# A fused token, scan and attention block on 8 cores: where the gate z and its Silu are made, one tap, one result transfer

## The chip, the cores and the metric

The kernel runs on all 8 cores of one Trainium2 chip. Each core takes two of the 16 images with their texts and works alone; no core waits for another. The metric is the device time of the slowest core in microseconds. Engines are named as in the profile: PE is TensorE (PEld its weight loads), DVE is VectorE, ACT is ScalarE, POOL is GpSimd, SP is SyncE, which here only issues transfers.

## The reference, cut to what matters

```python
h = concat([tokens(x), txt], axis=1)            # 16 x 114 x 192
h = h + mamba(layernorm(h))                     # two directions, 16 states
h = h + experts(layernorm(h))                   # three heads, gated top 2 of 3

def one_direction(xz, ...):
    xin, z = xz[:, :384], xz[:, 384:]
    xc = silu(causal_depthwise_conv(xin, conv_w, conv_b))     # 4 taps
    x_dbl = einsum('bdl,cd->bcl', xc, x_proj_w)               # dt_r, B, C
    dt = softplus(einsum('brl,dr->bdl', dt_r, dt_w) + dt_b)
    for t: h = h * exp(dt * A) + dt * B * u ; y = sum(h * C)
    return (y + u * D) * silu(z)
```

The gate `silu(z)` is the same for both directions, and z is a product of the normalised h with half of in_proj. It is needed only when the sums y of both directions are complete.

## The kernel before, in words

Each core holds 2 batches (B) of 114 tokens (T), NT = 228 columns. The inner width of 384 is three blocks of 128 partitions (DK). Ahead of the scans stand: tokens, centring, the variance and `rstd` (Ln and Exp of ACT), in_proj (L974), the normalised `xin` (DVE, L601), the convolution of direction 0 (blocks 0 and 1 as taps on DVE, L613, whose first tap for block 1 is made by ACT at L447; block 2 as four matmuls with diagonal weights), the Silus of the three blocks (ACT, L458 and L461), x_proj (PE, reads the three blocks in the order 2, 0, 1), a copy of its rows (DVE, L621), dt_proj (PE), and the softplus by Abs, Exp and Ln (ACT, L413 to L417) with corrections on DVE.

The scans are 24 blocks m, 12 of direction 0 and then 12 of direction 1, each of 2 units k (a unit is 4 states of one batch and one block of 128 channels). For a block m: ACT makes 4 exponentials `dA` (L408); PE makes the inputs dt*B*u by matmuls with a diagonal of B, in two halves, `inputs_first(m)` one block ahead and `inputs_second(m)`; DVE scans (L670); POOL multiplies by C (`weigh`, L355); PE turns and adds the products into the sums Y, two blocks later (`add_block(m - 2)`). Between the blocks stand single steps at places set by hand in five tables: `PE_AT`, `ACT_AT`, `DVE_AT`, `POOL_AT` (where POOL spreads the B diagonals of direction 1, L341) and `SPREAD0`. So direction 1's convolution, x_proj, dt_proj and softplus run in blocks 5 to 12 of direction 0 and 1; this stretch is the change of direction. Every engine has one queue in program order, and the order between engines is by semaphores.

`keep_warm` and `stay_warm` issue matmuls of zeros whose results nobody reads: `FILL` in blocks 1 and 2, `LOOP_FILL` in blocks 9 to 12 (128 columns each), `END_FILL` and `LAST_FILL` in the tail (512 columns each).

The gate: PE makes `token_variance` (L976, sums over channels that lie with tokens on partitions, into bank TURN) and `gate_proj(b)` (L978 and L983, into bank Y[b], which the sums need later); ACT makes `rstdT` (L438, L440) and then Silu(z * rstdT) into `zT` (L452), one batch on either side of the Silus of the convolution. Silu needs its own table: a table is loaded ahead of them (L444) and the one for Exp and Ln again behind (L463).

```python
def gate_silu(b):
    ac.wait_ge(s["rstdT"], 1)
    ac.wait_ge(s["zp"], b + 1)
    ac.activation(zT[:, b, :], gate_bank(b), ACT.Silu, scale=rstdT[:, b:b + 1]).then_inc(s["zs"], 1)
```

In the tail DVE multiplies the sums by `zT` (L719), PE turns them back and makes out_proj, then come the second layernorm and the experts. ACT copies batch 0 of the result (L574), DVE the two halves of batch 1 (L826), and SP issues one transfer for batch 0 (L283) and two for batch 1 (L286).

## Time and profile before

| what | us |
|---|---|
| median of 3 runs | 115.88 |
| the runs | 115.76, 115.88, 122.34 |
| the profiled execution | 115.39 |
| its span, slowest core (4) | 113.6 |
| spans of all cores | 111.7 to 113.6 |
| busy in the span: PE, DVE, ACT, POOL | 101.8, 78.1, 70.3, 65.3 |

The span is the time from the first to the last instruction of the core, and all times of the rows below count from its start. The profiled execution's own time is 1.8 us above its span, which is what lies around it. Busy shares are averages over stages; the timeline and the waits tell what holds a stage. A wait for several semaphores is put down to the one that the profile saw last. The granted clock of TensorE is given as a share of full speed, 2.4 GHz.

### The profile page before, as it was taken

The numbers are of one execution on the slowest core, as the hardware profiler recorded it, in microseconds if no ns is written. First come the engines' busy times: TensorE is split into PE (matmuls) and PEld (weight loads), VectorE is DVE, ScalarE is ACT, GpSimd is POOL, SyncE is SP. The second block draws the span as 40 slices with busy tenths as digits, with TensorE's granted clock in tenths as the row PEclk, the third lists the DMA queues.
The fourth block names the chain that finished last, engine by engine and source line by source line (L and its number), as shares of the span: only waits on it lengthen the run. The fifth ranks groups of instructions, "written<-read, shape, count | busy, mean of one in ns | idle before, by whom it ended". The sixth has DMA issues, their size and how long they took to land.

```text
span 113.6 us, 1976 instructions; the slowest of 8 cores (111.7 to 113.6 us)
## 1 busy us (share of the span) xinstructions
PE 101.8 (90%) x699; PEld 71.6 (63%) x699; DVE 78.1 (69%) x136; ACT 70.3 (62%) x179; POOL 65.3 (57%) x62
## 2 busy tenths in 40 slices
PE   5998999769899999999899999999999889999940
PEld 2376876455447666777675657676767677758730
DVE  0003176689996985699999998889888932679410
ACT  4000458979499998899995999998000013948510
POOL 8400940530299999796656999998989900400000
PEclk9999999999999999999999999999999999999997
DMA  3989930038500000288200000000000000000010
GB/s 97 207 217 263 202 71 24 19 117 324 220 6 0 0 6 5 54 180 339 85 6 3 0 0 0 0 6 0 0 0 0 0 6 0 3 3 0 0 40 22
DMA packets 3626, 7.16 MB, mean 63 GB/s; under 512 B 1552, under 2 KB 2483, under 8 KB 3360
## 3 DMA queue, kind: packets, MB, share of 16 engines
q1 hardware_dynamic: 3616, 7.04, 22.3%
q8 instruction: 5, 0.08, 0.3%
q14 instruction: 5, 0.04, 0.1%
HBM read 6.83 MB, written 0.20 MB: 62 GB/s over the span
## 4 chain that ended last, share of the span: by engine, by line
PE 70%; DVE 11%; ACT 6%; issue 5%; POOL 3%; DVEq 0%; POOLq 0%; ACTq 0%
PE ps L831 68%; DVE hs L670 6%; POOL hc L355 3%; ACT dA L408 2%; DVE dt L702 1%; ACT spl L417 1%; ACT spe L415 1%; DVE spr L695 1%; ACT spe L413 1%; PE ps L1134 1%; DVE zT L719 0%; DVE dtu L706 0%; POOL warm L295 0%; PE ps L1063 0%; DVE spr L774 0%
## 5 line engine op out<-in xcount | busy, mean ns | idle before, releaser
L670 DVE TENSOR_TENSOR_SCAN hs<-dA,ps 128x456 f32<-128x456 f32 x48 | 49.9, 1087 | 6.4 <-ACT dA L408 4.3
L355 POOL TENSOR_TENSOR hc<-hs,cbc 128x912 f32<-128x912 f32 (+1 forms) x26 | 46.5, 1801 | 6.7 <-DVE dtu L706 3.1
L408 ACT ACTIVATE dA<-dt,negA 128x226 f32<-128x226 f32 x96 | 37.3, 475 | 1.9 <-DVE dt L702 1.3
L831 PE MATMUL ps<-D,early 57*128 57x228 f32 x192 | 28.8, 394 | 2.1 <-DVE hs L670 1.1
L831 PE MATMUL ps<-c,hc 128*114 128x128 f32 x192 | 25.9, 278 | 0.7 <-POOL hc L355 0.7
L831 PEld LDWEIGHTS ps<-c,hc 128*114 128x114 f32 x192 | 20.4, 135 | 6.6 <-issue 4.0
L831 PEld LDWEIGHTS ps<-D,early 57*128 57x128 f32 x192 | 15.0, 185 | 11.4 <-issue 5.0
L831 PE MATMUL ps<-warm 128*128 128x128 bf16 (+1 forms) x57 | 11.1, 339 | 1.3 <-POOL warm L295 1.3
L341 POOL TENSOR_TENSOR D<-eye,bT 128x456 f32<-128x456 f32 x8 | 7.7, 967 | 7.9 <-DVE dtu L657 6.2
L831 PEld LDWEIGHTS ps<-warm 128*128 128x128 bf16 x57 | 4.6, 108 | 6.3 <-issue 4.7
L524 ACT ACTIVATE zs<-ps 128x342 f32<-128x342 f32 x1 | 0.5, 457 | 12.6 <-PE ps L1063 12.6
L316 POOL TENSOR_TENSOR D<-c 128x512 f32<-128x512 f32 x3 | 3.1, 1036 | 7.1 <-DMA c<-in_c 7.1
L435 ACT ACTIVATE sq<-cenA 96x228 f32<-96x228 f32 x2 | 0.8, 394 | 9.3 <-DVE cenA L595 9.3
L582 DVE TENSOR_TENSOR hT<-c 96x4 f32<-96x4 f32 x1 | 0.2, 161 | 8.6 <-DMA c<-in_c 8.6
L831 PE MATMUL ps<-xin,D 128*128 128x228 f32 (+3 forms) x24 | 5.8, 362 | 0.0
L383 POOL TENSOR_TENSOR xnO<-cenA,rstd 96x456 f32<-96x456 f32 x1 | 1.1, 1148 | 6.5 <-ACT rstd L393 6.5
L831 PEld LDWEIGHTS ps<-xin,D 128*128 128x128 f32 x24 | 4.2, 190 | 0.9 <-issue 0.6
L613 DVE SCALAR_TENSOR_TENSOR xc<-xin,c,xc 128x226 f32<-128x226 f32 (+2 forms) x6 | 2.5, 450 | 1.7 <-ACT xc L447 1.6
L831 PE MATMUL ps<-cenA,wqk 96*128 96x228 f32 (+2 forms) x16 | 3.7, 362 | 0.0
L831 PE MATMUL ps<-rows,wdt 13*128 13x228 f32 x12 | 3.1, 373 | 0.6 <-DVE rows L621 0.6
L831 PE MATMUL ps<-win,cenA 96*114 96x384 f32 x8 | 3.0, 494 | 0.0
L730 DVE TENSOR_TENSOR tap<-ps,rstd 32x228 f32<-32x228 f32 (+2 forms) x3 | 1.2, 386 | 2.6 <-ACT rstd L393 2.1
(164 smaller groups left out, 130.7 us busy)
## 6 DMA issues: line engine op xcount, KB each, us to landing
cbc<-c_rows SPq DMA_DIRECT2D x2, 1368.0 KB, 8.9
cbc<-c_rows SPq DMA_DIRECT2D x2, 456.0 KB, 5.0
early<-in_wtok SPq DMA_DIRECT2D x2, 288.0 KB, 4.8
win<-in_win SPq DMA_DIRECT2D x2, 288.0 KB, 7.6
wqk<-in_wqk SPq DMA_DIRECT2D x1, 312.0 KB
wout<-in_wout SPq DMA_DIRECT2D x1, 288.0 KB, 7.3
c<-in_c SPq DMA_DIRECT2D x1, 262.0 KB, 7.1
early<-in_pat SPq DMA_DIRECT2D x1, 216.0 KB, 2.9
```

Source lines behind the costliest of these rows:

```text
L316: gp.tensor_tensor(dst, ident.rearrange("p (o n) -> p o n", o=1).to_broadcast([128, n, 128]), src.rearrange("p (a o) -> p a o", o=1).to_br ...
L341: gp.tensor_tensor(diag_b(d)[:, q], eye[:].rearrange("p (x y c) -> p x y c", x=1, y=1) .to_broadcast([128, B, STATES, HALF]), b_cols[:, :, ...
L355: gp.tensor_tensor(o.rearrange("p (b n t) -> p b n t", b=n, t=T), x.rearrange("p (b n t) -> p b n t", b=n, t=T), c, ALU.mult).then_inc(s[" ...
L408: ac.activation(dst[:, n, :, lo:hi], bt(dt[:, d, i, :])[:, :, lo:hi], ACT.Exp, scale=negA[:, d, i, q * STATES + n:q * STATES + n + 1]).the ...
L413: ac.activation(spe[:, i, :], bank(DT_BANK[i]), ACT.Abs).then_inc(s["xabs"], 1)
L415: ac.activation(spe[:, i, :], spe[:, i, :], ACT.Exp, scale=-1.0).then_inc(s["xexp"], 1)
L417: ac.activation(spl[:, i, :], spe[:, i, :], ACT.Ln, bias=one[:]).then_inc(s["xlog"], 1)
L613: ve.scalar_tensor_tensor(y, bt(xin[:, i, :])[:, :, 0:T - k], cw[:, 0, i, 3 - k:4 - k], y, ALU.mult, ALU.add).then_inc(s["conv"], 1)
L670: ve.tensor_tensor_scan(o, a, b_, 0.0, op0=ALU.mult, op1=ALU.add).then_inc(s["hs"], 1)
L695: ve.scalar_tensor_tensor(flat(spr[:]), flat(spw[:]), -1.0, flat(spr[:]), ALU.add, ALU.subtract)\
L730: ve.tensor_tensor(scaled[p0:p1, j, :], ps[p0:p1, PROJ[j], 0:NT], r[p0:p1, :], ALU.mult)\
L831: return pe.matmul(o, w, x, start=start, stop=stop, **kw)
```

## The change

The gate's matmuls, its `rstdT` and its scaling go from ahead of the scans into the change of direction: `token_variance` in block 8 (bank PREP), `gate_proj` of batch 0 in block 9 and of batch 1 in block 11, both into bank TURN, each read by ACT with a Copy scaled by `rstdT` into `zT` (blocks 11 and 15), Ln and Exp of `rstdT` in block 9. One Silu over both batches follows behind the last exponential, with a table load on either side. The turned inputs of direction 1 all use bank PREP. Ahead of the scans ACT makes unit 1's first tap before the load of the Silu table. The warm matmuls are fewer: 1 for 2 in block 1, 2 for 5 in the tail, 6 for 33 in the loop. POOL spreads its first two diagonals of direction 1 behind blocks 5 and 6 in place of 6 and 7. The first addition no longer waits for the gate. ACT issues batch 0's result itself.

```diff
@@ -46,15 +46,15 @@
 
 
 
-PE_AT = {'x_proj': 5, 'dt_proj': 6, 'dt_last': 7, 'dtu': (10, 11, 12), 'skip': (15, 20)}
-ACT_AT = {'silu': 5, 'rows': 6, 'first': 7, 'exp': 8, 'log': 9, 'turned': (11, 13, 14), 'dx': (11, 15), 'woutc': 15}
+PE_AT = {'var': 8, 'gate': (9, 11), 'x_proj': 5, 'dt_proj': 6, 'dt_last': 7, 'dtu': (10, 11, 12), 'skip': (15, 20)}
+ACT_AT = {'var': 9, 'gate': (11, 15), 'silu': 5, 'rows': 6, 'first': 7, 'exp': 8, 'log': 9, 'turned': (11, 13, 14), 'dx': (11, 15), 'woutc': 15}
 DVE_AT = {'s1': (15, 16), 's2': 17, 'dt': (19, 21, 23)}
-POOL_AT = (6, 7, 11, 15)
+POOL_AT = (5, 6, 11, 15)
 SPREAD0 = (0, 2, 4)
-FILL = {1: 2, 2: 1}
-LAST_FILL = 5
+FILL = {1: 1, 2: 1}
+LAST_FILL = 2
 END_FILL = (1, 1)
-LOOP_FILL = {9: 12, 10: 8, 11: 9, 12: 4}
+LOOP_FILL = {11: 6, 12: 0}
 CONV_PE = 2
 XC_ORDER = (2, 0, 1)
 CONV_POOL = 2
@@ -212,7 +212,7 @@
 
         def gate_bank(b):
 
-            return bank(Y[b], T, DI)
+            return bank(TURN, T, DI)
 
         BACK = (0, 3)
 
@@ -222,7 +222,7 @@
 
         def turned_bank(i):
 
-            return bank((PREP, TURN)[i % 2], 128, B * 128, 256 * (i // 2))
+            return bank(PREP, 128, B * 128, 256 * (i % 2))
 
         def scaled_input(d, i):
 
@@ -247,7 +247,7 @@
                  "c_out c_in0 c_in1 c_in2 c_in3 negA0 negA bt bT0 bT1 D0 D1 turn dT0 dT1 dT2 dTd dx skip "
                  "attz dtp xabs xexp xlog w s1 s2 dtv dtuv bu bu_half dA hs hc hc_last ysum ysum_last yg0 yg1 ygT back0 back1 zp zs "
                  "opc cenO sqO varO rstdO xnO qke g1e glp gm1 gm2 gex wmean woutc small vp q0 sc mx "
-                 "pe_ pn ptp pte mix fin0 fin1 outd scaled proj").split()
+                 "pe_ pn ptp pte mix zc fin0 fin1 outd scaled proj").split()
         s = {n: ctx.enter_context(nc.semaphore("s_" + n)) for n in names}
         block = ctx.enter_context(nc.Block())
 
@@ -279,8 +279,6 @@
                     sp.dma_start(cbc[:, d, n0:n1, :],
                                  c_rows[d:d + 1, n0:n1, :].to_broadcast([128, n1 - n0, NT]))\
                       .then_inc(s["c_in%d" % (2 * d + k)], 16)
-            sp.wait_ge(s["fin0"], 1)
-            sp.dma_start(out[:, :, 0:T], fin[:, :, 0:T]).then_inc(s["outd"], 16)
             for m in range(CK):
                 sp.wait_ge(s["fin1"], m + 1)
                 sp.dma_start(out[:, m, T:2 * T], fin[:, m, T:2 * T]).then_inc(s["outd"], 16)
@@ -434,24 +432,14 @@
                 ac.wait_ge(s["cenA"], m + 1)
                 ac.activation(sq[:, m, :], cenA[0:CP, m, :], ACT.Square).then_inc(s["sqA"], 1)
             inverse_root("A", bank(7))
-            ac.wait_ge(s["varT"], 1)
-            ac.activation(rstdT[:], bank(TURN, T, B), ACT.Ln, bias=eps[0:T]).then_inc(s["lnT"], 1)
-            ac.wait_ge(s["lnT"], 1)
-            ac.activation(rstdT[:], rstdT[:], ACT.Exp, scale=-0.5).then_inc(s["rstdT"], 1)
             ac.wait_ge(s["ld_128"], 16)
             ac.activation(negA[:].rearrange("p d i n -> p (d i n)"), alog, ACT.Exp).then_inc(s["negA0"], 1)
-
-            ac.preload_act_table(ACT.Silu)
 
             ac.wait_ge(s["xinc"], 2)
             ac.activation(xc[:, 0, 1, :], xin[:, 1, :], ACT.Identity, bias=cb[:, 0, 1:2], scale=cw[:, 0, 1, 3:4])\
               .then_inc(s["conv01"], 1)
-            def gate_silu(b):
-                ac.wait_ge(s["rstdT"], 1)
-                ac.wait_ge(s["zp"], b + 1)
-                ac.activation(zT[:, b, :], gate_bank(b), ACT.Silu, scale=rstdT[:, b:b + 1]).then_inc(s["zs"], 1)
-
-            gate_silu(0)
+            ac.preload_act_table(ACT.Silu)
+
             for i in XC_ORDER:
                 if i == CONV_PE:
                     ac.wait_ge(s["conv2"], 1)
@@ -459,7 +447,6 @@
                 else:
                     ac.wait_ge(s["conv"], taps_done(3, i))
                     ac.activation(xc[:, 0, i, :], xc[:, 0, i, :], ACT.Silu).then_inc(s["xcs"], 1)
-            gate_silu(1)
             ac.preload_act_table_set(SETS)
 
             softplus0(0)
@@ -511,11 +498,26 @@
                     for k in range(DK):
                         ac.activation(woutc[:, k, :, 0:CP], wout[:, k, :].rearrange("p (m c) -> p m c", c=CP),
                                       ACT.Identity, bias=wmean[:, 1, k:k + 1]).then_inc(s["woutc"], 1)
+                if m == ACT_AT["var"]:
+                    ac.wait_ge(s["varT"], 1)
+                    ac.activation(rstdT[:], bank(PREP, T, B), ACT.Ln, bias=eps[0:T]).then_inc(s["lnT"], 1)
+                    ac.wait_ge(s["lnT"], 1)
+                    ac.activation(rstdT[:], rstdT[:], ACT.Exp, scale=-0.5).then_inc(s["rstdT"], 1)
+                if m in ACT_AT["gate"]:
+                    b = ACT_AT["gate"].index(m)
+                    ac.wait_ge(s["rstdT"], 1)
+                    ac.wait_ge(s["zp"], b + 1)
+                    ac.activation(zT[:, b, :], gate_bank(b), ACT.Copy, scale=rstdT[:, b:b + 1]).then_inc(s["zc"], 1)
                 if m in ACT_AT["turned"]:
 
                     i = ACT_AT["turned"].index(m)
                     ac.wait_ge(s["turn"], DK + i + 1)
                     ac.activation(dtuT[:, 1, i, :], turned_bank(i), ACT.Copy).then_inc(s["dTd"], 1)
+            ac.preload_act_table(ACT.Silu)
+            ac.wait_ge(s["zc"], B)
+            ac.activation(flat(zT[:]), flat(zT[:]), ACT.Silu).then_inc(s["zs"], 1)
+            ac.preload_act_table_set(SETS)
+
             def turned_back(x):
 
                 return x.rearrange("p i (b t) -> p i b t", t=T)
@@ -573,6 +575,8 @@
             ac.wait_ge(s["mix"], CK)
             ac.activation(fin[:, :, 0:T], bank(MIX[0][0][0], CP, CK * T).rearrange("p (m t) -> p m t", t=T), ACT.Copy)\
               .then_inc(s["fin0"], 1)
+            ac.wait_ge(s["fin0"], 1)
+            ac.dma_start(out[:, :, 0:T], fin[:, :, 0:T]).then_inc(s["outd"], 16)
 
         @block.vector
         def _(ve):
@@ -713,7 +717,7 @@
                 c = cbc[:, 1, NS - STATES:NS, T:2 * T]
                 ve.tensor_tensor(slot(hc, k).rearrange("p (n t) -> p n t", t=T),
                                  slot(hs, k).rearrange("p (n t) -> p n t", t=T), c, ALU.mult).then_inc(s["hc_last"], 1)
-            ve.wait_ge(s["zs"], B)
+            ve.wait_ge(s["zs"], 1)
             for b in range(B):
                 ve.wait_ge(s["ysum_last"], b + 1)
                 ve.tensor_tensor(zT[:, b, :], bank(Y[b], T, DI), zT[:, b, :], ALU.mult).then_inc(s["ygT"], 1)
@@ -866,7 +870,7 @@
 
                 for b in range(B):
                     for c in range(CK):
-                        last = mm(bank(TURN, T, 1, b), sq[:, c, b * T:(b + 1) * T], avg[:, 0:1], c == 0, c == CK - 1)
+                        last = mm(bank(PREP, T, 1, b), sq[:, c, b * T:(b + 1) * T], avg[:, 0:1], c == 0, c == CK - 1)
                 last.then_inc(s["varT"], 1)
 
             def keep_warm(n, bk):
@@ -937,8 +941,6 @@
             def add_block(m):
 
                 pe.wait_ge(s["hc"], m + 1)
-                if m == 0:
-                    pe.wait_ge(s["zs"], B)
                 add(2 * m)
                 add(2 * m + 1).then_inc(s["ysum"], 1)
 
@@ -971,21 +973,15 @@
             variance("A", 7)
             for i in range(1, DK):
                 in_proj(i, bank(i), cenA).then_inc(s["inp"], 1)
-            token_variance()
-            pe.wait_ge(s["ld_winz"], 16)
-            gate_proj(0)
             pe.wait_ge(s["diagc0"], 1)
             pe.wait_ge(s["xinc"], CONV_PE + 1)
             conv(0, CONV_PE, 3, 0, 0).then_inc(s["conv2"], 1)
-            pe.wait_ge(s["lnA"], 1)
-            gate_proj(1)
             pe.wait_ge(s["ld_128"], 16)
             x_proj(0, 3)
             pe.wait_ge(s["ld_wdt"], 16)
             pe.wait_ge(s["rows0"], 1)
             for i in range(DK):
                 dt_proj(0, i, bank(DT_BANK[i]))
-            pe.wait_ge(s["rstdT"], 1)
             turn_b(0)
             pe.wait_ge(s["diagc1"], CONV_POOL)
             conv(1, 0, PREP, 0, 4).then_inc(s["cv1"], 1)
@@ -1024,11 +1020,22 @@
                 if m == PE_AT["dt_last"]:
                     pe.wait_ge(s["bT1"], 1)
                     dt_proj(1, 2, bank(TURN))
+                if m == PE_AT["var"]:
+                    pe.wait_ge(s["s1"], DK + 1)
+                    token_variance()
+                for b in range(B):
+                    if m == PE_AT["gate"][b]:
+                        if b == 0:
+                            pe.wait_ge(s["ld_winz"], 16)
+                            pe.wait_ge(s["s1"], DK + 2)
+                        else:
+                            pe.wait_ge(s["zc"], b)
+                        gate_proj(b)
                 if m in PE_AT["dtu"]:
 
                     i = PE_AT["dtu"].index(m)
                     if i == 0:
-                        pe.wait_ge(s["s1"], DK + 2)
+                        pe.wait_ge(s["lnT"], 1)
                     if i == 2:
                         pe.wait_ge(s["dTd"], 1)
                     pe.wait_ge(s["dtuv"], DK + i + 1)
```

The order on PE ahead of the scans. `win,cenA 128x228` is in_proj, `avg,sq` the token variance, `win,cenA 114x384` the gate, `xin,D` the convolution's block 2, `xc,c` x_proj, `rows,wdt` dt_proj. Before:

```order
L831 MATMUL ps<-cenA,win 128x228 x4
L831 MATMUL ps<-avg,sq 114x1 x4
L831 MATMUL ps<-win,cenA 114x384 x2
L831 MATMUL ps<-xin,D 128x228
L831 MATMUL ps<-xin,D 128x2x113
L831 MATMUL ps<-xin,D 128x2x112
L831 MATMUL ps<-xin,D 128x2x111
L831 MATMUL ps<-win,cenA 114x384 x2
L831 MATMUL ps<-xc,c 44x228 x3
L831 MATMUL ps<-rows,wdt 128x228 x3
```

And now:

```order
L835 MATMUL ps<-cenA,win 128x228 x4
L835 MATMUL ps<-xin,D 128x228
L835 MATMUL ps<-xin,D 128x2x113
L835 MATMUL ps<-xin,D 128x2x112
L835 MATMUL ps<-xin,D 128x2x111
L835 MATMUL ps<-xc,c 44x228 x3
L835 MATMUL ps<-rows,wdt 128x228 x3
```

The variance and both gates have left the stretch between in_proj and x_proj.

PE in the change of direction, from the second half of block 9's inputs (`D,early`) on; `c,hc` are the additions, `c,dtu` the turned inputs of direction 1. Before:

```order
L831 MATMUL ps<-D,early 128x4x57 x2
L831 MATMUL ps<-warm 128x128 x12
L831 MATMUL ps<-D,early 128x4x57 x2
L831 MATMUL ps<-c,hc 114x128 x8
L831 MATMUL ps<-D,early 128x4x57 x2
L831 MATMUL ps<-warm 128x128 x8
L831 MATMUL ps<-D,early 128x4x57 x2
L1036 MATMUL ps<-c,dtu 128x128 x2
L831 MATMUL ps<-c,hc 114x128 x8
L831 MATMUL ps<-D,early 128x4x57 x2
L831 MATMUL ps<-warm 128x128 x9
```

And now, from the variance of block 8 on:

```order
L835 MATMUL ps<-avg,sq 114x1 x4
L835 MATMUL ps<-c,hc 114x128 x8
L835 MATMUL ps<-D,early 128x4x57 x4
L835 MATMUL ps<-win,cenA 114x384 x2
L835 MATMUL ps<-c,hc 114x128 x8
L835 MATMUL ps<-D,early 128x4x57 x4
L1043 MATMUL ps<-c,dtu 128x128 x2
L835 MATMUL ps<-c,hc 114x128 x8
L835 MATMUL ps<-D,early 128x4x57 x2
L835 MATMUL ps<-warm 128x128 x6
L835 MATMUL ps<-D,early 128x4x57 x2
L835 MATMUL ps<-win,cenA 114x384 x2
```

The warm matmuls of blocks 9, 10 and 12 have gone, and the two gates stand behind the first half of the inputs of blocks 10 and 12, ahead of an addition and of the next second half.

ACT ahead of the scans: `rstdT` is the token norm, `xc<-xin,c` the tap, `zT` the gate. Before:

```order
L393 ACTIVATE rstd<-rstd 128x228
L438 ACTIVATE rstdT<-ps,eps 114x2
L440 ACTIVATE rstdT<-rstdT 114x2
L442 ACTIVATE negA<-c 128x96
L444 ACT_TABLE_LOAD
L447 ACTIVATE xc<-xin,c 128x228
L452 ACTIVATE zT<-ps,rstdT 114x384
L458 ACTIVATE xc<-ps,c 128x228
L461 ACTIVATE xc<-xc 128x228 x2
L452 ACTIVATE zT<-ps,rstdT 114x384
L463 ACT_TABLE_LOAD
```

And now:

```order
L391 ACTIVATE rstd<-rstd 128x228
L436 ACTIVATE negA<-c 128x96
L439 ACTIVATE xc<-xin,c 128x228
L441 ACT_TABLE_LOAD
L446 ACTIVATE xc<-ps,c 128x228
L449 ACTIVATE xc<-xc 128x228 x2
L450 ACT_TABLE_LOAD
```

The tap stands ahead of the load, and between the two loads only the convolution's Silus are left.

## Rows read from the trace of the kernel before

**Rows 1.** The page, part 4: the chain that ended last, by engine.

```profile
PE 70%; DVE 11%; ACT 6%; issue 5%; POOL 3%; DVEq 0%; POOLq 0%; ACTq 0%
```

**Rows 2.** Timeline of PE, 13 to 23: start, us, engine, line, out<-in, count, [idle before].

```profile
14.54 0.87 PE L831 MATMUL ps<-avg,sq 96*114 96x1 f32 x8
...
16.63 1.69 PE L831 MATMUL ps<-xin,D 128*128 128x228 f32 x8
18.15 1.45 PE L831 MATMUL ps<-win,cenA 96*114 96x384 f32 x4
19.54 1.35 PE L831 MATMUL ps<-xc,c 128*44 128x228 f32 x6
21.46 0.81 PE L831 MATMUL ps<-rows,wdt 13*128 13x228 f32 x3 [0.57 <-DVE rows L621]
```

**Rows 3.** Timeline of ACT, 13 to 23.

```profile
13.68 0.39 ACT L393 ACTIVATE rstd<-rstd 128x228 f32<-128x228 f32 x1
...
16.13 1.28 ACT L444 ACT_TABLE_LOAD   x1
17.43 0.58 ACT L447 ACTIVATE xc<-xin,c 128x228 f32<-128x228 f32 x1
...
19.73 0.39 ACT L461 ACTIVATE xc<-xc 128x228 f32<-128x228 f32 x1 [0.46 <-DVE xc L613]
...
22.12 0.36 ACT L413 ACTIVATE spe<-ps 128x228 f32<-128x228 f32 x1 [0.22 <-PE ps L831]
```

**Rows 4.** Timeline of DVE, 13 to 23.

```profile
14.11 1.03 DVE L601 TENSOR_TENSOR xin<-ps,rstd 128x228 f32<-128x228 f32 x3 [2.42 <-ACT rstd L393]
...
15.48 0.94 DVE L613 SCALAR_TENSOR_TENSOR xc<-xin,c,xc 128x226 f32<-128x226 f32 x2
18.04 1.66 DVE L613 SCALAR_TENSOR_TENSOR xc<-xin,c,xc 128x226 f32<-128x226 f32 x4 [1.62 <-ACT xc L447]
```

**Rows 5.** Windows, 24 to 26: length; busy of PE, PEld, DVE, ACT, POOL; PEclk, DMA.

```profile
24.00:26.00 2.00, 1.05 (x8) 0.69 (x6) 1.82 (x6) 1.43 (x5) 0.28 (x1) 1.00 0.60 202
```

**Rows 6.** Timeline, 28 to 32: the fill of block 1 and ACT behind it.

```profile
30.41 0.61 PE L831 MATMUL ps<-warm 128*128 128x512 bf16 x2
...
31.27 0.38 ACT L474 ACTIVATE early<-ps 128x256 f32<-128x256 f32 x1 [1.57 <-PE ps L896]
```

**Rows 7.** Groups by form, PE: the fills of the loop; busy, mean ns, idle.

```profile
L831 PE MATMUL ps<-warm 128*128 128x128 bf16 x33 | 2.5, 220 | 0.0
```

**Rows 8.** Timeline of PE, 50 to 68: second half of block 12's inputs; addition of block 12.

```profile
60.14 0.66 PE L831 MATMUL ps<-D,early 57*128 57x228 f32 x4
...
66.95 1.09 PE L831 MATMUL ps<-c,hc 128*114 128x128 f32 x8 [0.18 <-POOL hc L355]
```

**Rows 9.** Timeline, 50 to 94: scans 24 to 27, products of blocks 12 to 14, scans from 32.

```profile
61.76 4.30 DVE L670 TENSOR_TENSOR_SCAN hs<-dA,ps 128x456 f32<-128x456 f32 x4
...
64.92 5.85 POOL L355 TENSOR_TENSOR hc<-hs,cbc 128x912 f32<-128x912 f32 x3
...
71.44 4.09 DVE L670 TENSOR_TENSOR_SCAN hs<-dA,ps 128x456 f32<-128x456 f32 x4 [0.62 <-ACT dA L408]
```

**Rows 10.** ACT: timeline of its last exponentials, and the group that follows them.

```profile
66.88 12.08 ACT L408 ACTIVATE dA<-dt,negA 128x226 f32<-128x226 f32 x32
...
L524 ACT ACTIVATE zs<-ps 128x342 f32<-128x342 f32 x1 | 0.5, 457 | 12.6 <-PE ps L1063 12.6
```

**Rows 11.** The end: timeline, and the issues by kind (KB each, us to landing).

```profile
105.12 0.52 DVE L810 TENSOR_TENSOR prob<-prob,rscl 114x342 f32<-114x342 f32 x1
...
108.83 0.62 SPq L283 DMA_DIRECT2D out<-hT  x1
108.83 0.66 DVE L826 COPY hT<-ps 96x114 f32<-96x114 f32 x2 [1.15 <-PE ps L831]
109.49 1.06 SPq L286 DMA_DIRECT2D out<-hT  x2
...
out<-hT SPq DMA_DIRECT2D x2, 42.8 KB, 3.1
```

## The prediction, made before the changed kernel ran

> **What bounds the kernel now.** I read the chain of waits first: 70% of the span is TensorE, 11% VectorE, 6% ScalarE [rows 1]. That is a share over stages, so I went on to the timeline, stage by stage, to see which wait ends last where the edits lie. The reader is to see four places.
>
> Ahead of the scans, TensorE works without a gap from 14.54 us on: token variance, gate batch 0, convolution, gate batch 1, and only at 19.54 x_proj of the first direction, which ends at 20.89 (19.54 + 1.35); the copy of its rows and dt_proj (21.46) follow, and everything later hangs on them [rows 2]. ScalarE meanwhile loads the Silu table at 16.13 and makes unit 1's first tap only behind it, at 17.43 [rows 3]; VectorE stands 1.62 us for that tap [rows 4].
>
> In the change of direction (about 49 to 64 us) VectorE and GpSimd hold each other up by turns and TensorE has room, which 33 small warm matmuls fill, 2.5 us in all [rows 7]. Behind it TensorE is the bound again, with GpSimd close: at 66.95 an addition waits for the product that GpSimd began at 64.92 [rows 8, 9]. At the end SyncE issues three result transfers one after another [rows 11].
>
> **The prologue.** Gone from TensorE ahead of x_proj are the token variance (0.87 us busy) and eight gate matmuls: the two batches take 19.54 - 18.15 = 1.4 us each from start to start, and with the variance 14.54 to 16.63 and 18.15 to 19.54, 3.5 us in all [rows 2]. The whole of it is not won, because the Silus of the convolution come next. I work them out. ScalarE ends rstd at 14.07, makes the small negA, and the tap once xin 1 is there (about 14.8: two thirds of the 1.03 us that begin at 14.11 [rows 4]), so 14.85 to 15.43; table load to 16.71 [rows 3]. VectorE's six taps now follow each other: 15.48 + 0.94 + 1.66 = 18.1, and up to 0.1 more if the now missing pause hid a delay; I take 18.2. The last Silu is 0.39: 18.6. The last third of x_proj starts 0.15 later and takes 1.35/3 = 0.45 and 0.1 to drain, so it ends at 19.3 instead of 20.89: **-1.6 us**. The cover: TensorE has ended the convolution at 15.2 + 1.7 = 16.9 and two thirds of x_proj by then. What is late next is ScalarE's load back: 18.6 + 1.28 = 19.9; the first dt_proj result comes at 22.12 - 1.6 = 20.5, so the load stays hidden by 0.6 us. Bounds: -1.1, if a third of that chain is longer than read, to -1.75, if VectorE's whole 1.62 us and a little queueing vanish.
>
> Everything from the copy of the rows on (dt, B, the diagonals, the C rows' transfers) waits for x_proj and moves with it. A table load in this trace costs 1.28 us, and the next ACTIVATE starts 0.02 us behind it (16.13 + 1.28 = 17.41, then 17.43) [rows 3]. So I keep the load at 1.28 and the 1.6 whole. Here a rule of the Trainium skill speaks against the change: "ScalarE: Activation LUTs", section "What ACT_TABLE_LOAD costs", puts a drain of 1.38 us on top of each load, 2.66 us a switch. An estimate by that page: the load back would end at 21.3, 0.8 us behind the dt_proj result, and the prologue would bring 0.8. The trace shows no such drain, and the measurement decides.
>
> **The fill of block 1.** Two 512-column fills took 0.61 us ahead of a transposition, for which ScalarE stood 1.57 us and TensorE after it [rows 6]. One fewer: **-0.2** (0 to -0.3).
>
> **The change of direction.** New on TensorE is that same 3.5 us, eight matmuls of one column and eight for the gate [rows 2]. Gone are 27 of 33 warm matmuls, 27/33 of 2.5 = 2.05 us busy [rows 7]. TensorE has 1.5 us more to do. I followed it block by block against VectorE's old times. Variance in block 8: TensorE waits for the first s1 of direction 1, and behind the wait stand an addition and the inputs of block 9, which VectorE needs 1 us later; no loss. Gate 0 in block 9: inputs of block 10 come at about the time that scan 20 wants them; 0 to 0.1. Block 11: 6 fills remain, the first half of block 12's inputs starts where it did, then gate 1 (1.4 us, waiting for ScalarE's copy of gate 0, which should be there a microsecond before) puts the second half at 60.14 + 1.4 = 61.5 [rows 8], ready at 62.1, where scan 24 began at 61.76 [rows 9]: 0.35 late, 0.5 for scan 26. GpSimd, whose product at 64.92 held TensorE till 66.95, then absorbs part. I carry **+0.35**. Bounds: -0.15, if GpSimd's diagonal, which no longer runs beside VectorE's s2, gives that back; +1.5 if all the extra work is paid.
>
> ScalarE there gets an Ln and an Exp of two columns, each shorter than the 0.39 of 228 columns [rows 3], and two copies of 384 columns, by the same row at most 0.39 x 384/228 = 0.66 us. Of the 32 exponentials that start at 66.88 (12.08 us, so 0.38 each) the first four are done by 68.4 [rows 10], while the scans that want them start at 71.44 [rows 9]; the view names ScalarE as what they waited for, but by the order of the code it must have been the inputs from TensorE, which came behind a skip term. So 3 us of cover for the second copy: 0, at worst +0.7. The turned inputs share one bank now, with a wait for the first's copy that stood there before: 0. GpSimd makes two diagonals one block sooner, and waits for bT if it is early: 0.
>
> **Behind the scans.** Two table loads and one Silu of 768 elements, 2 x 1.28 + at most 0.39 x 768/228 = 3.9 us, lie in ScalarE's idle 12.6 us [rows 3, 10]. With that cover gone it would be +3.9; there is 8.7 us more of it than is needed. Three fewer fills (LAST_FILL): the transposition of batch 0 starts up to 0.4 us earlier, but that of batch 1 waits for weights ready at 105.12 + 0.52 = 105.64 and everything behind it is queued [rows 11]: 0, at best -0.1.
>
> **The result.** SyncE issues batch 0 at 108.83, and so the first of batch 1 at 109.49, the second at 109.49 + 0.53 = 110.02, though VectorE's first copy is there at about 109.1 (half of 0.66 from 108.83, less the gap between the two) [rows 11]. With batch 0 on ScalarE's queue the second starts at 109.15 + 0.53 = 109.68: **-0.35**. A DMA issued by ScalarE is not in this trace. By the nearest row batch 0 lands 3.1 us after issue, 1.2 us ahead of the last; a slower queue costs nothing until then. Bounds -0.5 to +0.5.
>
> **The sum.** -1.6 - 0.2 + 0.35 - 0.35 = -1.8. The profiled execution took 115.39 us (span 113.6 and 1.8 around it), so 113.6; the median of the runs shown is 115.88, 0.5 above, so I forecast **114.1 us**, 1.6% faster. A measurement here tells about 2% (2.3 us) from no change.
>
> **Rivals.**
> A, all the gate's work is paid. For it: TensorE is 70% of the chain, and the second direction has no slack to win time back. Against: 33 fills fitted in there, so TensorE was not last in those blocks. -1.6 - 0.2 - 0.35 + 1.5 = -0.65: 115.2 us. Chance 0.16.
> B, the change of direction absorbs everything, and the taps, the fill and the outputs reach their better ends: -1.75 - 0.3 - 0.15 - 0.5 = -2.7, 113.2 us. For it: the blocks there are paced by VectorE and GpSimd. Chance 0.24 for gains over 2.3 us.
> C, the clock falls. With the gate gone TensorE has from 16.9 to about 20 us only x_proj and dt_proj, with three gaps of 0.3 to 0.6 us. If the granted clock falls from 2.4 to 1.2 GHz there, every matmul on the chain doubles until it rises. From 1.8 us of TensorE work at the lower clock the kernel is slower than before; with 5 us of it, 115.88 - 1.8 + 5 = 119.1. Against: from 24 to 26 us TensorE was busy 1.05 of 2.00 us and the clock stayed at 1.00, full speed [rows 5]. Chance 0.05.
> The Trainium skill, "TensorE: Matmul & The Clock Gate", section "HAM oscillation — how this bites in real kernels", tells of kernels whose bursts of matmuls stand between waits and start each at the half clock. By that this change, which removes both work and fills, is the wrong way round; the row at 24 us speaks against it as far as it goes.
> D, the load back to the Exp table is not hidden. For it: with the gate's Silus gone it stands right behind the last Silu of the convolution, 0.6 us ahead of what waits for it. If a switch cost a load and as much again (2 x 1.28 = 2.56, the far bound from rows 3), it would end at 18.6 + 2.56 = 21.2, 0.7 behind the dt_proj result; -0.9 - 0.2 + 0.35 - 0.35 = -1.1: 114.8 us. Against: the 0.02 us behind the load of rows 3. Chance, with other reasons for which the prologue falls short by as much, 0.12. The Trainium skill's drain, cited above, would be such a case.
> The forecast itself, gains of 1.3 to 2.3 us: 0.43.
>
> **How the numbers follow.** Faster by over 2% is B, 0.24; slower by over 2% is C, 0.05; the rest, 0.71, is within. The range leaves out C and the far end of B: 113.2 to 115.5.
>
> **What would show it.** Right: x_proj ends 1.6 us sooner; no wait of VectorE for the tap; ScalarE's Abs follows dt_proj and not the load; scan 24 starts 1.6 + 0.2 - 0.35 = 1.45 us sooner than before; the last transfer issues 1.8 us sooner; clock 1.00. Wrong: VectorE waiting for TensorE over a microsecond in blocks 10 to 13 (A), a granted clock under 1 before 30 us (C), an Abs behind the table load (D).

## The result, and the profile after

The changed kernel took 114.68 us (median of 4 runs, 114.23 to 114.85), the kernel before 115.97 beside it: ratio 0.9875, interval 0.9848 to 0.9903. A second session with 5 rounds (`again`) gave 0.9913 (0.9886 to 0.994). So it is faster by 0.9 to 1.3%, 1.0 to 1.45 us; 1.6% was forecast (114.1 us, range 113.2 to 115.5). Slow executions, most of them with one or two cores at a mean clock near 0.94 and a time over 117 us, are left out of every ratio and of every mean below that does not say otherwise, but not of the medians.

The ratio is that of the slowest core, so I look at all cores first. The view lists each core's span and mean granted clock; this is the changed kernel:

```profile
core 0: 112.5 us, clock 1.000
core 1: 112.3 us, clock 0.992
core 2: 110.6 us, clock 1.000
core 3: 112.1 us, clock 0.998
core 4: 112.6 us, clock 0.985
core 5: 111.9 us, clock 0.996
core 6: 111.2 us, clock 1.000
core 7: 113.0 us, clock 0.969
```

The slowest core, 7, is also the one with the lowest clock. Since cores start their work up to 1.2 us apart, I compare stretches between two marks of VectorE within a core, not times from the span's start. This table (worked out from the timelines of all cores) gives before, where the eight cores agree within 0.05 except in the last row, and after.

| stretch, from start to start | before | after, cores at 0.99 or more | after, core 7 |
|---|---|---|---|
| first `xin` to the copy of the rows | 6.82 | 4.97 to 5.26 | 4.98 |
| rows to `bT` | 2.03 | 2.03 | 2.60 |
| `bT` to the first scan | 5.11 | 5.11 | 6.31 |
| first scan to `spr` in block 8 | 21.03 | 20.82 | 20.71 |
| to the last `dtu` of direction 1 | 12.35 | 12.33 | 12.32 |
| to the first product with `zT` | 28.92 | 29.38 | 29.38 |
| to the first copy of the result | 18.46 | 18.46 (18.61 on some) | 18.45 |
| to the span's end, mean of 8 cores | 4.28 | 4.26 (with core 7) | |

**The prologue.** Timelines of PE, ACT and DVE, changed kernel, core 7, up to 20 us; they answer to [rows 2 to 4]:

```profile
15.68 1.76 PE L835 MATMUL ps<-xin,D 128*128 128x228 f32 x8 [0.58 <-DVE xin L605]
18.07 1.38 PE L835 MATMUL ps<-xc,c 128*44 128x228 f32 x6 [0.63 <-ACT xc L446]
20.02 0.81 PE L835 MATMUL ps<-rows,wdt 13*128 13x228 f32 x3 [0.57 <-DVE rows L625]
```

```profile
18.42 0.39 ACT L449 ACTIVATE xc<-xc 128x228 f32<-128x228 f32 x1 [0.21 <-DVE xc L617]
18.83 1.28 ACT L450 ACT_TABLE_LOAD   x1
20.68 0.36 ACT L411 ACTIVATE spe<-ps 128x228 f32<-128x228 f32 x1 [0.56 <-PE ps L835]
```

```profile
14.50 1.03 DVE L605 TENSOR_TENSOR xin<-ps,rstd 128x228 f32<-128x228 f32 x3 [2.42 <-ACT rstd L391]
15.45 0.39 DVE L609 TENSOR_SCALAR xc<-xin,c 128x228 f32<-128x228 f32 x1
15.87 2.52 DVE L617 SCALAR_TENSOR_TENSOR xc<-xin,c,xc 128x226 f32<-128x226 f32 x6
```

x_proj ends at 18.07 + 1.38 = 19.45, which is 4.95 behind the first xin, where it was 20.89 - 14.11 = 6.78 [rows 2, 4]. The six taps stand in one group with no wait. The load back ends at 20.11, and the Abs waits 0.56 us for TensorE, not for the load.

**The clock.** The windows give length, busy time of PE, PEld, DVE, ACT and POOL, then the granted clock. Changed kernel, core 7:

```profile
16.00:18.00 2.00, 1.43 (x8) 1.08 (x6) 1.93 (x6) 1.64 (x3) 0.00 (x0) 1.00 0.10 33
18.00:20.00 2.00, 1.38 (x6) 0.56 (x7) 1.44 (x3) 1.77 (x3) 1.45 (x3) 1.00 0.07 24
20.00:22.00 2.00, 1.98 (x9) 1.38 (x9) 0.90 (x2) 1.37 (x5) 0.22 (x1) 0.68 0.10 24
22.00:24.00 2.00, 2.00 (x6) 1.80 (x7) 1.72 (x7) 1.10 (x3) 0.99 (x1) 0.50 0.04 4
24.00:26.00 2.00, 2.00 (x8) 1.62 (x6) 1.31 (x5) 1.73 (x5) 0.00 (x0) 0.50 0.91 177
26.00:28.00 2.00, 1.91 (x10) 0.81 (x8) 1.74 (x6) 1.79 (x5) 0.00 (x0) 0.62 0.99 327
```

After two windows in which TensorE was busy 1.43 and 1.38 of 2.00, the clock goes to 0.50, its level of 1.2 GHz, till about 27.5 us. Core 2 of the same execution had 1.37 and 1.43 there and kept 1.00. The same convolution (first row of each pair; core 2, then core 7) shows what the lower level costs:

```profile
20.42 1.79 PE L835 MATMUL ps<-xin,D 128*128 128x228 f32 x8
23.17 0.44 PE L900 MATMUL ps<-c,dtu 128*128 128x128 f32 x2 [0.96 <-DVE dtu L661]
```

```profile
21.90 3.37 PE L835 MATMUL ps<-xin,D 128*128 128x228 f32 x8
25.06 0.63 PE L900 MATMUL ps<-c,dtu 128*128 128x128 f32 x2
```

The convolution takes 3.37 for 1.79, and the wait of 0.96 for dtu is gone because TensorE comes too late. The first scan is (2.60 - 2.03) + (6.31 - 5.11) = 1.8 us later than on a core at full clock: nearly the whole gain.

**The change of direction and behind it.** Core 2, at full clock: PE with gate 1, DVE at scan 24, ACT behind the last exponentials. They answer to [rows 8 to 10].

```profile
55.70 0.66 PE L835 MATMUL ps<-D,early 57*128 57x228 f32 x4
56.28 1.55 PE L835 MATMUL ps<-win,cenA 96*114 96x384 f32 x4
...
57.89 1.04 PE L835 MATMUL ps<-c,hc 128*114 128x128 f32 x8
58.85 1.04 PE L835 MATMUL ps<-D,early 57*128 57x228 f32 x8
```

```profile
58.85 0.40 DVE L710 TENSOR_TENSOR dtu<-dt,xc 128x228 f32<-128x228 f32 x1
59.61 4.31 DVE L674 TENSOR_TENSOR_SCAN hs<-dA,ps 128x456 f32<-128x456 f32 x4 [0.36 <-PE ps L835]
```

```profile
76.85 1.28 ACT L516 ACT_TABLE_LOAD   x1
78.15 0.85 ACT L518 ACTIVATE zT<-zT 114x768 f32<-114x768 f32 x1
79.01 1.28 ACT L519 ACT_TABLE_LOAD   x1
89.38 0.46 ACT L526 ACTIVATE zs<-ps 128x342 f32<-128x342 f32 x1 [9.09 <-PE ps L1070]
```

Scan 24 now waits 0.36 us for its inputs, as forecast. On core 0 it starts 46.02 us behind the first xin, where it was 47.65 before (61.76 - 14.11 [rows 9, 4]): 1.6 us sooner, for 1.45 forecast. The two loads and the Silu take 3.44 us, and ScalarE still stands idle for 9.09 behind them.

**The end**, core 7, for [rows 11]:

```profile
109.25 0.69 ACTq L579 DMA_DIRECT2D out<-hT  x1
109.25 0.67 DVE L830 COPY hT<-ps 96x114 f32<-96x114 f32 x2 [1.15 <-PE ps L835]
109.55 0.81 SPq L284 DMA_DIRECT2D out<-hT  x2
```

From the first copy to the end of the last issue it is 109.55 + 0.81 - 109.25 = 1.11 us on every core, where it was 109.49 + 1.06 - 108.83 = 1.72 [rows 11].

### The profile page after: what moved, and what is told of

The parts are those of the page before. It is cut to its first block, busy times and chain, and to the rows that moved or that the text cites. A ratio compares the mean times of both kernels' runs of the same rounds, so it can differ in the third digit from the quotient of the medians.

```text
span 113.0 us, 1917 instructions; the slowest of 8 cores (110.6 to 113.0 us)
## 1 busy us (share of the span) xinstructions
PE 102.7 (91%) x668; PEld 71.8 (64%) x668; DVE 78.0 (69%) x136; ACT 73.7 (65%) x182; POOL 65.3 (58%) x62
## 4 chain that ended last, share of the span: by engine, by line
PE 82%; DVE 9%; issue 3%; ACT 2%; POOL 1%; DVEq 0%; POOLq 0%
PE ps L835 80%; DVE hs L674 3%; POOL hc L353 1%; DVE prob L814 1%; DVE xin L605 1%; PE ps L1043 1%; PE ps L900 1%; DVE nmax L785 1%; DVE zT L723 1%; POOL warm L293 0%; PE ps L1070 0%; PE ps L1141 0%; ACT xc L446 0%; ACT rstd L389 0%; DVE spr L778 0%
## 5 line engine op out<-in xcount | busy, mean ns | idle before, releaser
L835 PE MATMUL ps<-warm 128*128 128x512 bf16 (+1 forms) x26 | 8.7, 474 | 1.3 <-POOL warm L293 1.3
L835 PE MATMUL ps<-xin,D 128*128 128x228 f32 (+3 forms) x24 | 7.8, 463 | 0.6 <-DVE xin L605 0.6
L835 PEld LDWEIGHTS ps<-xin,D 128*128 128x128 f32 x24 | 5.4, 249 | 2.0 <-issue 1.7
L835 PEld LDWEIGHTS ps<-warm 128*128 128x128 bf16 x26 | 2.9, 123 | 5.2 <-issue 3.9
L835 PE MATMUL ps<-rows,wdt 13*128 13x228 f32 x12 | 3.6, 427 | 0.6 <-DVE rows L625 0.6
L835 PE MATMUL ps<-xc,c 128*44 128x228 f32 x12 | 2.7, 362 | 0.6 <-ACT xc L446 0.6
L835 PEld LDWEIGHTS ps<-rows,wdt 13*128 13x128 f32 x12 | 2.2, 204 | 1.3 <-issue 1.3
```

What stands on the lines that cost most here:

```text
L835: return pe.matmul(o, w, x, start=start, stop=stop, **kw)
```

## The experiments

Theories after the result: the gain is the gate's absence from TensorE's prologue, in part taken back by the clock on some cores (T1); against it, that the tap and the queue carry a share, as I had counted (T2), and that what is missing is work paid in the change of direction (T3). "Low cores" below are cores with a mean clock of 0.986 or less. They are counted over the executions that are not left out, so the longest falls are not among them; those are counted apart, as executions with a core under 0.96.

**The changed kernel again** (`again`), unchanged, 5 rounds.

> The changed kernel once more, nothing altered. Theory (the clock of TensorE falls on some cores between about 20 and 28 us, because TensorE stands between the convolution and dt_proj): of the 8 cores some, 1 to 4, show a granted clock under 1 there, and on those the first scan comes 0.5 to 1.8 us later after xin than on the others (12.1 us after the first xin). Rival (the fall in the first profile was a chance event that has nothing to do with the kernel): all 8 cores at 1.00 there. Time about 114.5 to 114.7 by both.

Ratio 0.9913. Over `again` and the first comparison 31 of 72 cores were low, of before 4 of 80. The median core went from 113.7 to 111.9 us, the slowest of each execution only from 114.25 to 113.14 (mean). Typical cores gained 1.8, the slowest 1.1. This fits T1.

**Fills where the gate was** (`fill_gaps`):

```diff
             conv(0, CONV_PE, 3, 0, 0).then_inc(s["conv2"], 1)
+            keep_warm(3, Y[0])
...
             x_proj(0, 3)
+            keep_warm(2, Y[0])
```

> Warm matmuls of 512 columns in the two waits that the gate's matmuls used to cover: three behind the convolution of block 2, two behind x_proj. Theory (idle TensorE lets the clock fall): no core falls between 20 and 28 us, the first scan comes about 12.1 us behind the first xin on all of them (0.1 to 0.2 more if the fills are in x_proj's way), and the time is 0.3 to 0.8 us under the changed kernel's, 113.8 to 114.3. Rival (chance, or power of the chip): as many cores fall as without the fills, and the time is the same or 0.2 above.

Ratio 0.9858 (0.9829 to 0.9886), no low core in 40; one of the six executions had a core at 0.941. Windows of core 2:

```profile
16.00:18.00 2.00, 1.95 (x10) 1.19 (x10) 1.96 (x6) 1.39 (x4) 0.06 (x1) 1.00 0.07 25
18.00:20.00 2.00, 1.96 (x11) 0.80 (x10) 1.18 (x3) 1.57 (x2) 1.62 (x3) 1.00 0.07 24
20.00:22.00 2.00, 2.00 (x13) 1.70 (x12) 1.54 (x8) 1.76 (x5) 0.68 (x1) 1.00 0.10 26
22.00:24.00 2.00, 1.04 (x7) 0.70 (x6) 1.85 (x5) 1.43 (x5) 0.32 (x1) 1.00 0.15 46
```

TensorE is busy through 16 to 22, and the stretch of 1.04 in 2.00 that follows does not lower the clock, like that of [rows 5] before. The slowest core's mean came to 112.58. The intervals of this and of `again` touch at 0.9886.

**Only the first group of fills** (`fill_conv_only`).

> Only the three warm matmuls behind the convolution of block 2, none behind x_proj. Theory A (TensorE's idle time as a whole between 17 and 21 us decides, and half of the fills makes a fall rarer, not impossible): between 0 and 2 in 8 cores show a clock of 0.986 or lower, against 31 of 72 without fills and 0 of 40 with both. Theory B (only the wait behind the convolution counts): none. Time 114.3 to 114.8.

0.9875 (0.9837 to 0.9913), 16 of 48 cores low, the same third as without fills and more than either theory expected: the fills behind the convolution alone do not hold the clock, and the pair behind x_proj is needed. They may make the falls shorter. None of the 16 is under 0.975, where 20 of the 57 low cores of the kernels without fills are at 0.970 or less, and the mean of the slowest core came 1.50 us under the kernel before. But two executions that are left out had cores at 0.965, so this is not shown.

**Repeated, and with a third group** (`fill_gaps_again`, `fills_three`; the third is `keep_warm(3, Y[0])` behind direction 1's first convolution block).

> fill_gaps once more, beside fills_three on the same chip. It gave 0.986 before; if that was more than the chip's and the day's scatter, it gives 0.984 to 0.988 and lies below the 0.991 of again. If the fills bring nothing in the median, it gives 0.989 to 0.991.

> The changed kernel with the fills behind the convolution (3) and x_proj (2), and 3 more of 512 columns behind the first block of direction 1's convolution, where TensorE stood 0.96 us for dtu at 22.6 in fill_gaps (core 2). If the falls of the clock that are left (executions with a core at a mean clock near 0.94) begin in that pause, the granted clock stays 1.00 on all cores, fewer of the executions have such a core, and the ratio is 0.983 to 0.987. If they have another cause, as many are left as with two groups of fills, and the three matmuls only delay the first turned input by up to 0.3 us: 0.986 to 0.990.

0.9864 (0.9826 to 0.9903) and 0.986 (0.982 to 0.990); low cores 0 of 40 and 0 of 48. In the repeat, too, no core is low; its ratio overlaps that of `out_by_sync_again` beside it (below, 0.9864 to 0.9931). The third group adds nothing and does not end the executions with a core under 0.96 (1 of 7, and 1 of 6 without it). The slowest core, as a mean over executions and against the kernel before in the same session, gained 1.67, 1.61 and 1.66 us in the three kernels with both groups of fills, and 1.11 and 1.22 in `again` and `out_by_sync_again`, which have none: the clock costs the changed kernel 0.4 to 0.55 us.

**The tap back behind the load** (`tap_behind_load`: the two statements of L439 and L441 exchanged), **and the tap first in the kernel before** (`before_tap_first`, the same exchange there).

> ScalarE makes unit 1's first tap behind the load of the Silu table again, everything else as changed. The prediction counted the tap's move as what ends VectorE's 1.62 us wait. Rival theory: with the token norm gone from ScalarE's queue the load may begin at once behind negA, 1.2 us sooner, so the tap is there about 16.5, when VectorE has just ended its first two taps (16.7): no wait, and the same time within 0.1 us from the first xin to the copy of the rows (4.98). If the move of the tap were what brings the gain, VectorE would wait 1 us or more and that stretch would be 6 us.

> The kernel before, with one part of the change: unit 1's first tap ahead of the load of the Silu table. Theory (in the kernel before x_proj waited for TensorE, whose second gate ended at 19.54, not for the taps): the wait of 1.62 us at VectorE goes, and yet the stretch from the first xin to the copy of the rows stays at 6.8 us. Rival (VectorE's wait for the tap held x_proj): that stretch falls to 5.3 us or less.

With the tap behind the load, xin to rows stays 4.98 to 5.36 (ratio 0.9897, 0.9858 to 0.9936), and VectorE does not wait for it (core 2):

```profile
16.00 2.52 DVE L617 SCALAR_TENSOR_TENSOR xc<-xin,c,xc 128x226 f32<-128x226 f32 x6
```

With the tap first in the kernel before, VectorE's 1.62 us of [rows 4] shrink to 0.20, yet xin to rows is 6.82 on all eight cores. DVE, PE, then ACT, core 2:

```profile
17.02 1.66 DVE L613 SCALAR_TENSOR_TENSOR xc<-xin,c,xc 128x226 f32<-128x226 f32 x4 [0.20 <-ACT xc L445]
...
21.33 0.39 DVE L621 COPY rows<-ps 44x228 f32<-44x228 f32 x1 [1.99 <-PE ps L831]
```

```profile
18.56 1.46 PE L831 MATMUL ps<-win,cenA 96*114 96x384 f32 x4
19.94 1.35 PE L831 MATMUL ps<-xc,c 128*44 128x228 f32 x6
```

```profile
19.11 0.67 ACT L461 ACTIVATE xc<-xc 128x228 f32<-128x228 f32 x2
```

The taps are ready at 18.68, and x_proj starts at 19.94 because gate 1 is ahead of it in the queue; the pause has moved to VectorE's copy of the rows, 1.99 us. In the changed kernel the token norm no longer stands ahead of ScalarE's load, so in either order the tap is in time. The tap's move is worth nothing in either kernel; this half of T2 falls.

What is left is the gate and the token norm, and they left two queues at once. No run took them off TensorE alone. ScalarE's last Silu of the convolution ends 5.27 us behind the first xin here (19.11 + 0.67 - 14.51) and 4.31 in the changed kernel (18.42 + 0.39 - 14.50), so with ScalarE's queue as it is here x_proj could not have ended as early as it does in the changed kernel. How the 1.84 us divide between the two queues is open.

**Without gate 1's matmuls** (`no_gate1`: `gate_proj(1)` returns at once, and the semaphore of batch 0 lets both of ScalarE's copies go, so the gate of batch 1 is left out of the result).

> The changed kernel without the four matmuls of the gate of batch 1 (block 11); ScalarE scales batch 0's bank a second time in their place, so the gate of batch 1 is left out of the result. Theory (gate 1 puts the second half of block 12's inputs 1.4 us back, and what VectorE and GpSimd do not absorb stays): scan 24 starts without a wait, and the stretch from the last dtu of direction 1 to the first product with the gate, 28.92 us before and 29.38 after, is back at 28.9 to 29.0. Rival (the 0.46 us come from ScalarE's second copy, or from the gate of batch 0): it stays at 29.3 or more.

The stretch from the last `dtu` to the product with `zT` is 28.92 to 28.93 on all cores, as before the change; with gate 1 it is 29.35 to 29.40. Scan 24 no longer waits (core 1):

```profile
59.54 0.40 DVE L710 TENSOR_TENSOR dtu<-dt,xc 128x228 f32<-128x228 f32 x1
59.86 4.30 DVE L674 TENSOR_TENSOR_SCAN hs<-dA,ps 128x456 f32<-128x456 f32 x4
```

ScalarE's second copy and the gate of batch 0 are still there, so the cost of the change of direction is gate 1's matmuls, 0.46 us, and T3 has no more than that. The total (117.06) says nothing of it: core 5 had a mean clock of 0.941 and stood at 0.50 from about 21.4 to 35 us:

```profile
22.00:24.00 2.00, 2.00 (x6) 1.67 (x6) 1.47 (x6) 1.57 (x4) 0.99 (x1) 0.50 0.01 0
32.00:34.00 2.00, 2.00 (x9) 1.02 (x7) 1.68 (x3) 0.32 (x2) 1.88 (x2) 0.50 0.52 208
```

On that core the stretches from rows to `bT`, to the first scan and to `spr` in block 8 are 2.39, 6.79 and 22.85 us, where a core at full clock has 2.03, 5.11 and 20.82: a fall of this length costs 4.1 us.

**Batch 0's result by SyncE again** (`out_by_sync`, `out_by_sync_again`: the two lines of the issue moved back to SP's program).

> SyncE issues batch 0's result again, everything else as changed. By the prediction: the last issue comes 0.35 to 0.5 us later after the last copy begins, and the time from the start of VectorE's last copies to the end of the span grows by the same 0.35 us over the changed kernel's mean of 4.26 us over the cores. Rival (the landing, not the issue, sets the end, as transfers from two queues go over the same engines): that stretch is the same within its scatter of 0.5 us, as it was between before (4.28) and after (4.26).

> The changed kernel, but SyncE issues the transfer of batch 0 as before. My prediction had ScalarE's queue bring 0.35 us. The stretch from the last copy of the result to the span's end was 4.28 us before, 4.26 after and 4.32 in the first look at this kernel, so now I expect no difference: a ratio like that of the changed kernel, 0.988 to 0.991, and the stretch 4.2 to 4.4 us on the mean of the cores. If the queue did bring 0.35, the stretch is 4.6 and the ratio 0.991 to 0.994.

Of the first only one execution counts (113.74 us), so it has no ratio; the second gave 0.9897 (0.9864 to 0.9931), not to be told from 0.9875 or 0.9913. The two profiles point to different sides: 4.32 us from first copy to span's end in the first, as the rival had it, and 4.53 in the second, near what the 0.35 would give. The stretches say more. From first copy to the end of the last issue: 1.70 with SyncE alone, 1.11 with ScalarE, on all cores. From there to the span's end, mean of 8 cores: 2.56, 3.08, 2.62 and 2.82 in the four profiles with SyncE; in the nine with ScalarE 2.47 to 3.74. Means 2.77 and 3.14, so of the 0.60 won at the issue 0.37 seems to go again in the landing, and 0.2 is left, with a standard error of about 0.16 over the profiles. A single profile's mean scatters from 3.58 to 4.84 us for the whole stretch, so one pair of traces could have shown any sign.

**GpSimd's work moved away** (`fills_pool`: `fill_gaps`, and `minus` goes from ahead of the diagonals to the tail, `eye` behind `negA`). In some cores the first tap of VectorE took longer than 0.39 us. POOL, then DVE, of `fill_gaps`, core 4:

```profile
14.15 2.03 POOL L314 TENSOR_TENSOR D<-c 128x512 f32<-128x512 f32 x2
```

```profile
15.31 1.00 DVE L609 TENSOR_SCALAR xc<-xin,c 128x228 f32<-128x228 f32 x1
16.35 2.52 DVE L617 SCALAR_TENSOR_TENSOR xc<-xin,c,xc 128x226 f32<-128x226 f32 x6
```

It ends 0.13 us behind GpSimd's diagonals (16.18, 16.31), and xin to rows is 5.60 there in place of 4.98.

> Both places of fills, and GpSimd's two small operations (minus, 0.54 us, and eye, 0.30) behind the work that VectorE's tap chain meets. Theory (GpSimd's diagonals, begun late on cores whose constants land late, hold VectorE's first tensor_scalar till they end plus 0.13 us, and the taps are on the path now): the stretch from the first xin to the copy of the rows, 4.98 to 5.60 over the cores before this edit, is 4.98 to 5.1 on all but one core, and the slowest core gains 0.1 to 0.4 us: 114.0 to 114.4. Rival (the scatter comes from elsewhere): the stretch still reaches 5.3 or more on two cores or more, and the time is that of the fills alone, 114.5.

Xin to rows 4.98 to 5.06 on all eight cores, and the tap on core 4 is 0.41 us: the cause is shown for this stretch. Two executions gave 114.60 and 114.64, and four had a core near 0.94; there is no ratio, so whether it moves the slowest core is open. `fill_gaps` is faster than the kernel before beyond its interval; against the changed kernel its gain is shown by the low cores and the slowest core, not by ratios that stand clear of each other.

## Why the prediction was right, and where it was not

**The prologue, -1.6.** Cores whose tap GpSimd does not delay show -1.84, a little beyond the far bound of -1.75; the mean of the eight is -1.75. The taps ended 0.2 us and x_proj 0.24 us sooner than I had worked out (less the 0.39 by which core 7 began later, 18.00 and 19.06; forecast 18.2 and 19.3). The size was near; a step was wrong: I let the pause of 1.62 us for the tap be part of the gain, and its end come from the tap's new place. The runs credit all of it to the gate and the token norm having gone from the two queues.

**The load back (D).** Cover 0.6 forecast, 0.56 measured, so D is out. Nor does a table load carry a drain in any of the rows: the Silu at 78.15 starts 0.02 us behind the load (76.85 + 1.28), which goes against the 1.38 us of the Trainium skill, "ScalarE: Activation LUTs", section "What ACT_TABLE_LOAD costs".

**The fill, -0.2.** The stretch from the first scan to `spr` in block 8 is 0.21 shorter, and ScalarE's wait of 1.57 [rows 6] is 1.35 (core 2):

```profile
28.70 0.38 ACT L461 ACTIVATE early<-ps 128x256 f32<-128x256 f32 x1 [1.35 <-PE ps L900]
```

No run took the fill alone.

**The change of direction, +0.35.** Measured +0.46 - 0.02 = +0.44; cause and place as forecast (inputs of scan 24 behind gate 1); mis-sized by 0.1. A, 1.5 us paid, is ruled out.

**Behind the scans, LAST_FILL: 0.** Both 0; idle cover of 9.09 left where 8.7 was forecast.

**The result, -0.35.** The issue came 0.60 sooner, more than the 0.34 of my sum, as SyncE issues two transfers in 0.81 where I had spaced them by the old 0.53. What arrived is about -0.2 and not told from 0. I took a transfer's landing to be independent of when and by which queue it is issued; between the two groups of profiles it differed by 0.37, about twice its standard error, so why is open.

**The sum.** On cores at full clock: -1.84 - 0.21 + 0.44 - 0.2 = -1.8, the forecast's number. That it is the same is in part luck: the prologue brought 0.24 more than I had carried, and the change of direction and the result 0.09 and 0.15 less. The median core went 113.7 to 111.9.

**The clock (C, 0.05).** This step failed. I gave a fall before 30 us a chance of 0.05 and wrote "clock 1.00" among the signs; it happened on about a third of the cores: 57 of 160 low in the kernels with the change and no added fills, 13 of 312 before, none of 144 with both groups of fills. It costs 0.3 to 0.5 us for a short fall, 1.8 for one as on core 7, and 4.1 for one as on core 5 of `no_gate1`, which is near the 5 of my case C. The four executions of the first comparison had no core under 0.96, and so the total stayed in the range. Of all 29 with the change and no added fills 8 had one; they took 117.4 to 118.5 us, more than the kernel before. My argument against it was the row of 24 to 26 us before, busy 1.05 of 2.00 at full clock [rows 5]. But before it TensorE had been busy without a break:

```profile
16.00:18.00 2.00, 2.00 (x11) 1.72 (x10) 0.42 (x1) 1.97 (x4) 0.53 (x1) 1.00 0.08 29
18.00:20.00 2.00, 2.00 (x9) 0.99 (x8) 1.93 (x5) 1.47 (x5) 0.21 (x1) 1.00 0.10 32
```

That is the kernel before, core 4. One pause behind full work did not tell what several half-filled stretches do. The rule of the Trainium skill ("TensorE: Matmul & The Clock Gate", section "HAM oscillation — how this bites in real kernels"), bursts of matmuls between waits start at the half clock, gave the direction. It is not the same case: the waits there are of 3 to 5 us, the gaps of core 7 were 0.57 to 0.63, and its matmuls of 18.07 and 20.02 still began at full clock. But the convolution behind them took 3.37 us for 1.79.

So what lies between the forecast -1.8 and the measured -1.0 to -1.45 is for 0.4 to 0.55 us the clock; the rest is within the intervals.

**Open.** Why some cores fall and others with the same work do not (core 7 and core 2 above). Of executions with a core under a mean clock of 0.96 there were 7 in 25 with both groups of fills, 3 in 11 with the first group, 8 in 29 with the change alone and 1 in 44 before; what starts them was not found, and the fills do not end them. Counting every execution, the means are 115.6 us with both groups, 115.7 with the change alone and 116.5 before, so the 0.9 to 1.3% hold only where no core falls that far. Moving gate 1 to another block was not tried.

## What to carry to other kernels

Work taken from ahead of a chain is worth only what stands until the next thing that the chain waits for: here 1.8 of the 3.5 us of TensorE's work, as the taps and Silus of the convolution came next. A wait of another engine that ends in the same place brings nothing when it is removed (1.62 us removed, 0.00 won). Where TensorE loses work, look at the windows that it leaves half filled one after another, at every core's clock and at every execution, and try refilling them with matmuls nobody reads as part of the same change. A term of a few tenths at the last transfers needs many profiles, not one pair.

## What the runs showed of the hardware

- A VectorE TENSOR_SCALAR of 128x228 takes 0.39 us, and 1.00 on core 4 of `fill_gaps`, where GpSimd's diagonals run beside it; it then ends 0.13 us behind them.
- The granted clock differs by core within one execution: 0.969 to 1.000 for the same program. A convolution of 1.79 us takes 3.37 where it is 0.50.
- An issue by ScalarE's queue took 0.69 us where SyncE's took 0.62; the landing behind the last issue took 1.7 to 4.3 us on single cores.
